# VectorE normalises an attention unit between its two accumulating adds instead of behind them

### Which function is being tuned?

```python
Q = x @ W_q; K = x @ W_k; V = x @ W_v              # split into heads
Qr, Kr = rope(Q), rope(tile(K))
weights = softmax(Qr @ Kr.T / 128 ** 0.5)          # over 2048 keys
x = layernorm(x + (weights @ tile(V)) @ W_o)
d = gelu(x.astype(float16) @ W0.T + bias0).astype(float16)
x = layernorm(x + (d @ W1.T + bias1).astype(float16))
```

### What was edited?

The normalisation of unit u-1 is moved ahead of the add n = 2 of unit u in VectorE's program. It still waits for the reciprocal (`rden_s`) and for the last value matmul of its unit (`av_mm`); the semaphores, their counts and the other engines are as before.

```diff
                 rope_q(u + 1)
             add(u, 0, P[0].ap(), P[2].ap(), 8 * u + 3)
             add(u, 1, accD.ap(), P[4].ap(), 8 * u + 5)
-            add(u, 2, accD.ap(), P[6].ap(), 8 * u + 7)
             if u:
                 normalise(u - 1)
+            add(u, 2, accD.ap(), P[6].ap(), 8 * u + 7)
         add(NU - 1, 3, accD.ap(), P[7].ap(), 8 * NU)
         normalise(NU - 1)
```

### Where does the old version spend its time?

How to read it: one execution, slowest core, us unless ns; L and a number is a source line. 1 busy time by engine, 2 the same in 40 slices (tenths; PEclk the granted TensorE clock), 3 DMA queues, 4 the chain that set the end, 5 groups by cost and what they waited for, 6 DMA issues and landing times.

```text
span 1534.9 us, 18529 instructions; the slowest of 8 cores (1531.2 to 1534.9 us)
## 1 busy us (share of the span) xinstructions
PE 1484.8 (97%) x6912; PEld 668.3 (44%) x6912; DVE 627.7 (41%) x658; ACT 427.5 (28%) x475; POOL 338.3 (22%) x283
## 2 busy tenths in 40 slices
PE   5799999999999899999999999999999999999997
PEld 2344444444444345544444444444444444444443
DVE  0244899999999635403103103103013013022057
ACT  0011787787777404620010010010110100100122
POOL 7000565555554500370100100100100100001000
PEclk9999999999999999999999999999999999999999
DMA  9960235101111790364480570660850940921513
GB/s 141 164 94 15 55 56 79 32 15 28 29 42 32 177 176 2 70 104 74 64 143 13 83 137 1 105 115 1 124 95 1 146 74 2 167 51 23 87 65 155
DMA packets 42389, 116.59 MB, mean 76 GB/s; under 512 B 4032, under 2 KB 16320, under 8 KB 41152
## 3 DMA queue, kind: packets, MB, share of 16 engines
q0 software_dynamic: 38128, 96.48, 39.6%
q1 hardware_dynamic: 4176, 18.94, 3.5%
HBM read 203.49 MB, written 8.39 MB: 138 GB/s over the span
## 4 chain that ended last, share of the span: by engine, by line
PE 81%; issue 7%; DVE 4%; ACT 4%; DMA 2%; POOL 1%; ACTq 0%; DVEq 0%; POOLq 0%
PE ps L318 26%; PE ps L302 25%; PE ps L254 7%; PE ps L228 4%; PE ps L187 4%; PE ps L289 4%; PE ps L202 3%; PE ps L144 3%; PE ps L148 3%; DMA wks<-wk 2%; ACT P L338 2%; DVE att L455 1%; DVE r L507 1%; DVE stt L474 1%; ACT lnd L395 1%
## 5 line engine op out<-in xcount | busy, mean ns | idle before, releaser
L318 PE MATMUL ps<-w1s,dg 128*128 128x512 bf16 x2048 | 444.3, 379 | 1.5 <-DVE r L507 1.2
L507 DVE TENSOR_TENSOR r<-r,ps 128x1024 f32<-128x1024 f32 x128 | 156.1, 1220 | 692.9 <-PE ps L318 692.9
L302 PE MATMUL ps<-x1T,w0s 128*128 128x512 bf16 x1792 | 387.9, 379 | 0.0
L318 PEld LDWEIGHTS ps<-w1s,dg 128*128 128x128 bf16 x2048 | 199.9, 98 | 244.6 <-issue 4.3
L338 ACT ACTIVATE P<-ps 128x1024 bf16<-128x1024 f32 x256 | 261.2, 1023 | 78.6 <-PE ps L202 71.5
L302 PEld LDWEIGHTS ps<-x1T,w0s 128*128 128x128 bf16 x1792 | 175.3, 98 | 211.4
L384 ACT ACTIVATE dg<-ps,b0fm 128x1024 bf16<-128x1024 f32 x56 | 62.4, 1114 | 711.6 <-PE ps L302 711.6
L450 DVE TENSOR_TENSOR accD<-accD,P 128x1024 f32<-128x1024 f32 x64 | 186.6, 2916 | 10.2 <-ACT P L338 4.0
L228 PE MATMUL ps<-P,kv 128*128 128x512 bf16 x512 | 152.2, 379 | 8.9 <-DVE att L455 8.0
L538 POOL TENSOR_TENSOR accP<-P,P 128x1024 f32<-128x1024 bf16 x32 | 92.8, 2900 | 278.0 <-ACT P L338 142.8
L202 PE MATMUL ps<-qr,kv 128*128 128x512 bf16 x512 | 152.1, 379 | 1.5 <-ACT P L338 1.3
(11 more groups left out here) (66 smaller groups left out, 826.8 us busy)
## 6 DMA issues: line engine op xcount, KB each, us to landing
w0s<-w POOLq DMA_DIRECT2D x64, 512.0 KB, 14.2
w1s<-w POOLq DMA_DIRECT2D x64, 512.0 KB, 18.4
wqs<-wq POOLq DMA_DIRECT2D x16, 512.0 KB, 5.3
r<-xn SPq DMA_DIRECT2D x8, 1024.0 KB, 8.6
out<-r SPq DMA_DIRECT2D x16, 512.0 KB, 3.0
xo<-xT POOLq DMA_DIRECT2D x8, 512.0 KB, 57.0
woA<-wo POOLq DMA_DIRECT2D x16, 256.0 KB, 5.9
woB<-wo POOLq DMA_DIRECT2D x8, 512.0 KB, 23.4
```

Source lines behind the costliest of these rows:

```text
L302: mm = T.matmul(bank(2 * (c % 2) + hq), w0s[c][:, dc, :], x1T[:, dc, hq * B:(hq + 1) * B], start=dc == 0, stop=dc == DC - 1)
L318: mm = T.matmul(bank(4 + 2 * dh + nb), dg[c][:, t * 128:(t + 1) * 128], w1s[c][:, o:o + B], start=c == 0, stop=c == NCK - 1)
L507: DV.tensor_add(half, half, PT[2 + dh].ap()).then_inc(f2_add, 1)
```

### What were the times without the change?

| what | us |
|---|---|
| time, median of 3 | 1537.46 |
| the profiled execution's own time | 1536.94 |
| its span, slowest core (core 4) | 1534.9 |
| spans of the other cores | 1531.2 to 1534.8 |
| TensorE matmul busy, whole span | 1484.8 (97%) |
| in the 100 us from 300 to 400 (attention): TensorE busy | 98.11 |
| the same stretch: VectorE busy | 95.44 |
| the same stretch: ScalarE busy | 78.37 |
| the same stretch: Pool busy | 50.57 |
| first value matmul of two successive units | 347.98 and 359.54 |

### Did it help?

Faster: a run takes 0.60% less time than it did.

| what | before | after |
|---|---|---|
| time, median, us | 1537.46 | 1528.28 |
| ratio, 95% interval | | 0.9940, 0.9926 to 0.9953 |
| the profiled execution's own time, us | 1536.94 | 1527.16 |
| span of the slowest core, us | 1534.9 (core 4) | 1525.4 (core 7) |
| spans of the others, us | 1531.2 to 1534.8 | 1520.4 to 1525.1 |

The change made the kernel 9.2 us (0.6%) faster; 13.5 us (1537.46 to 1524) had been forecast. Each time is the median of all executions of a kernel, and the ratios leave out those in which one half of the cores ran at a lower clock. The last row of the table is the attention stage of each core: it became 8 to 12 us shorter.

The account below looks back on a forecast made before the run. VectorE, not TensorE, was taken to set the pace in the attention units. TensorE's waits and refills, 8.0 + 1.4 + 28 x 0.16 = 13.9 us, less half a microsecond, led to 1524 us, range 1520 to 1530.

Parts of the forecast that it names:

- The direction and the mechanism: Attention units: normalisation moves into VectorE's stretch blocked by Pool, taking some 0.6 us of 11.56 off its chain; faster 0.88.
- The step that no row of the kernel before showed: In VectorE's blocked stretch, the normalisation, with one input in PSUM, runs while Pool adds, from near 356.0 to 356.7.
- The strongest way to the other side: Pool blocks the normalisation too; the add ends 0.6 us later, each unit is delayed 0.1 us: 1540 us; slower 0.03.
- TensorE becoming the limit: Attention units: TensorE loses 0.36 us per unit, less than leaves VectorE's chain, so it sets the pace and waits go.
- a refill of its pipeline: TensorE behind each wait for the normalisation: a matmul pair takes 0.59 us instead of 0.43, 0.16 us each time.
- the sum: TensorE's waits 8.0 us, 1.4 us before the output projection and 28 x 0.16 us of refills: 13.9 us.
- The term that was mis-sized: End of the attention stage: TensorE's waits of 2.5 us and 1.4 us before the output projection, counted as won.
- half a microsecond for the first and last units: First and last attention units: ScalarE's exponentials bind there, so half a microsecond was taken off the gain.

### Why was the prediction right, and where it was too large?

**The direction and the mechanism were right.** Main cause: in each attention unit VectorE's add of P6 is blocked until Pool's second add is done, and the normalisation now runs in that blocked time. It takes 0.69 us wholly inside Pool's add, the blocked add still ends 1.09 us behind Pool's, and VectorE's chain is some 0.6 us shorter per unit. The unit went from 11.56 to 11.23 us, and the time from 1537.46 to 1528.28 us (1524 had been forecast). That the chain's length is what counts, and not the earlier place of the normalisation, which frees the PSUM bank that TensorE was seen to wait for, was shown by giving the chain its 0.6 us back and leaving the normalisation early: with an unused VectorE instruction of 0.68 us behind the add the kernel took 1538.84 us, and VectorE 11.56 us per unit, as before the change. TensorE ran ahead at 11.22 us for some ten units, used up the 2.4 us by which the bank was early, and then waited for the normalisation again. The wait that the trace named told which engine was late; what made it late was the length of the loop behind it.

**The step that no row of the kernel before showed held.** The prediction took from the Trainium skill that an operation with one input in PSUM can run while Pool (there GpSimd) adds. An unused instruction with one SBUF input in the same place cost nothing (0.68 us long, a unit of 11.23 us, 1529.07 us in all); one with two SBUF inputs took 2.02 us there, ended behind Pool's add, and the kernel took 1545.31 us. The Trainium skill (SBUF — State Buffer, "Who interferes with whom") says that a VectorE instruction with two SBUF inputs contends with a GpSimd instruction that reads SBUF, and that one with at most one, outside the 2-port perf modes, does not. These traces agree: 0.68 against 2.02 us in the same place.

**The strongest way to the other side did not come.** It had the normalisation blocked by Pool too, at 1540 us. Pool does block an operation of that length, but here only the one with two SBUF inputs (1545.31 us).

**TensorE becoming the limit was right.** Per unit the prediction had 0.36 us to win, TensorE's mean wait and a refill of its pipeline; VectorE's last adds began 11.23 us apart instead of 11.56, so 0.33 us were won, and TensorE had no wait for a normalisation left in the regular units. Over 27 units that is 9 us, of 9.8 in the sum.

**The term that was mis-sized is the end of the stage.** The prediction counted the last waits before the output projection, 2.5 and 1.4 us, as won and took off half a microsecond for the first and last units. Instead other waits stood there. In all other units Pool's first add waits for the rotation of the next unit's queries, and so comes behind sumD, VectorE's last add of the unit before. The last unit has no such rotation. Before the change the 2.5 us wait of TensorE had kept that unit's exponentials late, and Pool's add with them (512.30, behind the end of sumD at 510.83). With the wait gone the exponentials came early, Pool's add was recorded from 499.30 on core 7, and it met sumD: on cores 4 to 7 sumD took 4.49 us instead of 1.23 and TensorE waited 3.7 us for it, on cores 0 to 3 the next adds were blocked and TensorE waited 2.1 us for the normalisation. On cores 4 to 7 the attention stage so became only 8.4 to 10.0 us shorter, about the 9 us of the regular units: the end of the stage gave nothing there. On core 7 the granted clock was 0.68 and 0.63 in the two stretches of 5 us from 500, behind that wait. With Pool's first add of the last unit made to wait for sumD, and nothing else changed, the kernel took 1524.18 us, the attention stage 356.1 to 356.2 us on every core (369.1 to 369.8 before). The stage was then 13.0 to 13.7 us shorter than before the change, where the forecast had 13.4, so what the sum had put at the end of the stage was there to be won; the change alone did not win it, because it loosened an order. Not all of the 4.1 us between 1528.28 and 1524.18 us is such a loss: the clock had fallen at the end of the stage before the change too (0.77 in the 5 us from 510 on core 0, 0.76 in those from 515 on core 7), and with the added wait it stayed at 1.00 on every core. The sum had no term for the clock, and that it comes so near 1524 is in this part luck.

**What stays open.** Why the meeting of the two adds goes one way on cores 0 to 3 and the other on cores 4 to 7 is not settled; sumD started some 1.25 us ahead of Pool's add by the profile on every core (498.05 against 499.30 on core 7, 495.65 against 496.89 on core 0). How the 4.1 us split between the waits and the slower clock was not tried.

### What carries over to other kernels?

Where two engines block each other, look for operations that don't take part in the contention and put them into the blocked stretch: there they were free, and behind it the same 0.68 us made the unit 0.33 us longer. The engine whose wait the trace shows need not be the limit; add a known length to the suspected chain and see whether the time follows, over enough turns of the loop for a lead to be used up. And a wait that is removed may have kept two other engines in order: look at the first and last turns of the loop, where the usual waits are missing, and put the order there with a wait of its own.

### What did the runs show of the hardware?

An instruction's recorded start did not tell who would come first: VectorE's sumD was recorded from 498.05, Pool's add only from 499.30, yet sumD ended at 502.54, 1.09 us behind Pool's (501.45). On core 0, with 1.24 us between the same starts, sumD ran at 1.23 us. The Trainium skill (Perfetto Trace Analysis, "GPSIMD Engine Instruction") says that a GpSimd instruction's span in a profile should be treated as unreliable; that is in line with these two rows, but does not explain them.

The clock of TensorE fell behind its wait of 3.75 us: the granted clock of the two 5 us stretches was 0.68 and 0.63, and a pair of matmuls was modelled at 1.06 us instead of 0.59, that is at the lower of its two levels (1.2 and 2.4 GHz) for part of them. With that wait cut to 0.5 us the clock of the same stretches was 1.00. A wait alone did not decide it: behind the 2.1 us wait of cores 0 to 3 the lowest stretch of 5 us had 0.73, 0.66 and 0.66 on cores 0, 1 and 3, and core 2 stayed at 1.00.
